# The attention's output projection: one full float32 product against three products of rounded and remaining parts

### What is the reference?

```python
h = h + _L0_attn_ref(_layernorm(h, axis=-1), ...)   # ends in the projection:
    z = jnp.einsum('bhqk,bkhm->bqhm', pattern, v)
    attn_out = jnp.einsum('bqhm,hmd->bqd', z, W_O) + b_O
...
    y_tok = y.reshape(E * cap, Dx)[didx]             # read back rows
    out = (cw[:, None] * y_tok).reshape(N, TOP_K, Dx).sum(axis=1)
```

### What was edited?

`wo` gives way to `wos`, a rounded part and a remainder of the weights; the weights are read into `raw`, and split on ScalarE and VectorE once, in step -2. ScalarE's copy of the outputs writes the rounded part of `zs`, and a new VectorE instruction, at the head of each step (for pair 2 ahead of the second round of keys), writes the remainder. Each projection has 18 float32r products in place of six float32 ones. The rows read back (`part`) lie over `kT` and `qT`, and loads of the expert weights into `raw` wait for the split and for the product of the value bias with `wo`.

```diff
-        wo = sb("wo", [128, HP, D])
+        wos = sb("wos", [128, 2, HP, D], f32r)
-        zs = sb("zs", [128, 2, HP, PT])
+        zs = sb("zs", [128, 2, 2, HP, PT], f32r)
+        wo = raw[:, 0:HP * D].rearrange("q (c d) -> q c d", c=HP)
-        part = sb("part", [PT, TOPK, PAIRS, D])
+        kflat = kT[:].rearrange("p a b c d -> p (a b c d)")
+        part = [f[0:PT, n:n + PAIRS * D].rearrange("q (p d) -> q p d", p=PAIRS) for f, n in ((kflat, 0), (qflat, 4 * D))]
...
-            sp.dma_start(wo[:], w_o).then_inc(ld_wo, 16)
+            sp.wait_ge(wlo_ready, 1)
+            sp.dma_start(wo, w_o).then_inc(ld_wo, 16)
...
             sp.wait_ge(wlo_ready, 3)
+            sp.wait_ge(wo_ready, 1)
+            sp.wait_ge(bo_done, 1)
             for j in range(2):
                 load_w13(j, j)
...
             def project(p):
                 pe.wait_ge(z_ready, p + 1)
+                if p == 0:
+                    pe.wait_ge(wo_ready, 1)
...
                 for c in range(HP):
-                    last = mm(ps[0:PT, 6, 0:D], zs[:, p % 2, c, :], wo[:, c, :], start=(c == 0), stop=(c == HP - 1))
+                    mm(ps[0:PT, 6, 0:D], zs[:, p % 2, 0, c, :], wos[:, 0, c, :], start=(c == 0), stop=False)
+                    mm(ps[0:PT, 6, 0:D], zs[:, p % 2, 0, c, :], wos[:, 1, c, :], start=False, stop=False)
+                    last = mm(ps[0:PT, 6, 0:D], zs[:, p % 2, 1, c, :], wos[:, 0, c, :], start=False, stop=(c == HP - 1))
...
-                A(zs[:, p % 2].rearrange("q h (i t) -> q i h t", i=2), ps[:, 4:6, 0:HP * TOK].rearrange("q i (h t) -> q i h t", t=TOK), ACT.Copy).then_inc(z_ready, 1)
+                A(zs[:, p % 2, 0].rearrange("q h (i t) -> q i h t", i=2), ps[:, 4:6, 0:HP * TOK].rearrange("q i (h t) -> q i h t", t=TOK), ACT.Copy).then_inc(zhi_ready, 1)
...
+                if s == -2:
+                    act.wait_ge(ld_wo, 16)
+                    A(wos[:, 0], wo, ACT.Copy).then_inc(wohi_ready, 1)
...
+            def outputs_lo(p):
+                dve.wait_ge(zhi_ready, p + 1)
+                V.tensor_tensor(zs[:, p % 2, 1].rearrange("q h (i t) -> q i h t", i=2), ps[:, 4:6, 0:HP * TOK].rearrange("q i (h t) -> q i h t", t=TOK),
+                                zs[:, p % 2, 0].rearrange("q h (i t) -> q i h t", i=2).bitcast(f32), ALU.subtract).then_inc(z_ready, 1)
...
             for s in range(-2, PAIRS + 1):
                 if s == PH - 1:
                     normalise(PH)
+                if in_pairs(s - 1) and s != PH - 1:
+                    outputs_lo(s - 1)
                 if in_pairs(s - 3):
                     place_rows(s - 3)
                 if in_pairs(s + 2) and s != PH - 2:
                     soften(s + 2)
+                if s == -2:
+                    dve.wait_ge(wohi_ready, 1)
+                    V.tensor_tensor(wos[:, 1], wo, wos[:, 0].bitcast(f32), ALU.subtract).then_inc(wo_ready, 1)
...
                 if s == PH - 2:
+                    outputs_lo(s)
                     keys(1, range(HP))
                     soften(s + 2)
```

More of the change, by code:

```diff
@@ L190, in vit_block @@
         sm_ready, exp_ready, p_ready = (sem(x) for x in ("sm_ready", "exp_ready", "p_ready"))
-        pt_ready, z_ready = (sem(x) for x in ("pt_ready", "z_ready"))
+        pt_ready, zhi_ready, z_ready, wohi_ready, wo_ready = (sem(x) for x in ("pt_ready", "zhi_ready", "z_ready", "wohi_ready", "wo_ready"))
         h2_ready, mv2_ready, scale2_ready, index_ready = (sem(x) for x in ("h2_ready", "mv2_ready", "scale2_ready", "index_ready"))
@@ L254, in load_part @@
             rows_ = parts[k * N + b * n * PT:k * N + (b + 1) * n * PT, :]
-            engine.dma_start(part[:, k, b * n:(b + 1) * n, :], rows_.rearrange("(p q) d -> q p d", q=PT)).then_inc(ld_part[k][b], 16)
+            engine.dma_start(part[k][:, b * n:(b + 1) * n, :], rows_.rearrange("(p q) d -> q p d", q=PT)).then_inc(ld_part[k][b], 16)
         @block.sync
@@ L1293, in add_part @@
                 dve.wait_ge(ld_part[k][b], 16)
-                return mark(V.tensor_tensor(base[:, some, :], base[:, some, :], part[:, k, some, :], ALU.add))
+                return mark(V.tensor_tensor(base[:, some, :], base[:, some, :], part[k][:, some, :], ALU.add))
             front = add_part(0, 0)
```

### What does the profiler show before the change?

How to read it: one execution, slowest core, us unless ns; L and a number is a source line. 1 busy time by engine, 2 the same in 40 slices (tenths; PEclk the granted TensorE clock), 3 DMA queues, 4 the chain that set the end, 5 groups by cost and what they waited for, 6 DMA issues and landing times.

```text
span 203.6 us, 4922 instructions
## 1 busy us (share of the span) xinstructions
PE 191.0 (94%) x1924; PEld 175.4 (86%) x1924; DVE 126.6 (62%) x383; ACT 92.3 (45%) x190; POOL 66.7 (33%) x106
## 2 busy tenths in 40 slices
PE   7888999999999998999999799999999999999981
PEld 2878899998998996989998584799999999999971
DVE  0267855876573055998896547568477477495283
ACT  2052640135454602284676416458657557553110
POOL 8641500103034000267668533520514514514000
PEclk9999999999999999999999969999999999999999
DMA  6999966006100000001001003096559669514553
GB/s 189 393 399 423 372 198 251 3 5 220 51 0 5 0 0 3 8 27 35 18 15 33 27 16 91 18 309 205 184 179 299 209 218 292 158 30 111 127 117 118
DMA packets 11813, 27.26 MB, mean 134 GB/s; under 512 B 3173, under 2 KB 7108, under 8 KB 10608
## 3 DMA queue, kind: packets, MB, share of 16 engines
q1 hardware_dynamic: 8976, 24.30, 35.4%
q0 software_dynamic: 2304, 2.21, 3.9%
q10 hardware_dynamic: 512, 0.46, 0.8%
HBM read 24.15 MB, written 5.77 MB: 147 GB/s over the span
## 4 chain that ended last, share of the span: by engine, by line
PE 65%; DMA 11%; DVE 10%; issue 5%; POOL 3%; ACT 2%; SPq 2%; POOLq 1%; DVEq 0%
PE ps L451 9%; PE ps L421 6%; PE ps L588 5%; PE ps L345 5%; PE ps L441 3%; DMA part<-parts 3%; DMA slots<-row,slot 2%; PE ps L428 2%; PE ps L399 2%; DMA parts<-qT,toke 2%; DMA xp<-patches 2%; PE ps L402 2%; PE ps L400 2%; PE ps L401 2%; PE ps L403 2%
## 5 line engine op out<-in xcount | busy, mean ns | idle before, releaser
L945 POOL DMA_INDIRECT parts<-qT,toke x12 | 17.2, 1431 | 35.2 <-ACT qT L822 33.3
L915 POOL DMA_INDIRECT slots<-row,slot x16 | 16.0, 1001 | 34.8 <-issue 22.0
L1244 DVE TENSOR_TENSOR v<-v,ps 128x246 f32<-128x246 f32 x32 | 12.5, 407 | 15.8 <-ACT v L810 15.8
L588 PE MATMUL ps<-xp,v 128*123 128x192 f32 x128 | 22.0, 326 | 0.0
L1165 DVE TENSOR_TENSOR wqkv<-raw,wqkv 128x1024 fp32r<-128x1024 f32 x16 | 19.5, 1222 | 3.9 <-ACT wqkv L749 3.2
L588 PEld LDWEIGHTS ps<-xp,v 128*123 128x123 f32 x128 | 20.6, 186 | 0.0
L451 PE MATMUL ps<-wo,zs 128*98 128x192 f32 x96 | 19.0, 353 | 0.8 <-ACT zs L715 0.8
L569 PE MATMUL ps<-zeA,wqkv 128*128 128x246 f32 x64 | 18.5, 290 | 0.0
L705 ACT ACTIVATE prob<-sm 128x588 f32<-128x588 f32 x8 | 5.7, 707 | 27.8 <-DVE sm L1004 27.8
L573 PE MATMUL ps<-zeA,wqkv 128*128 128x246 f32 x64 | 18.0, 281 | 0.2 <-DVE zeR L1239 0.2
L451 PEld LDWEIGHTS ps<-wo,zs 128*98 128x98 f32 x96 | 16.3, 177 | 2.1 <-ACT zs L715 1.1
(11 more groups left out here) (183 smaller groups left out, 487.7 us busy)
## 6 DMA issues: line engine op xcount, KB each, us to landing
raw<-w SPq DMA_DIRECT2D x8, 1025.0 KB, 6.3
xp<-w SPq DMA_DIRECT2D x8, 384.0 KB
xp<-patches SPq DMA_DIRECT2D x8, 294.0 KB, 5.1
raw<-w_qkv SPq DMA_DIRECT2D x3, 768.0 KB, 6.2
slots<-blank SPq DMA_DIRECT2D x8, 196.0 KB, 4.5
xp<-slots SPq DMA_DIRECT2D x8, 196.0 KB, 4.9
parts<-zeros SPq DMA_DIRECT2D x1, 1176.0 KB, 8.7
part<-parts SPq DMA_DIRECT2D x4, 294.0 KB
```

The source lines that it names most:

```text
L588: last = mm(ps[0:EROWS, 6 + r, 0:D], hT[:, j, jt, r * EROWS:(r + 1) * EROWS], w2s[:, j, jt, :], start=(jt == 0), stop=(jt == JT - 1))
L945: P.indirect_dma_start(parts, bass.IndirectOffsetOnAxis(toke[:, e, r:r + 1], 0), ye[0:EROWS, e % 2, r, :], None, bounds_check=TOPK * N + E ...
```

### How long did it take before?

| quantity | before |
|---|---|
| time, median of three | 206.94 us |
| profiled execution | 205.19 us, span 203.6 us, granted TensorE clock 0.99 |
| TensorE (PE) busy | 191.0 us, 94% of the span |
| VectorE (DVE) busy | 126.6 us, 62% |
| ScalarE (ACT) busy | 92.3 us, 45% |
| projection (L451) on the chain that ended last | 9% of the span |

### Did it help?

Run time went up by 1.5%.

The kernel after the change takes 208.55 us (median of 10 runs); the kernel before took 205.68 us beside it. The ratio is 1.0148, with a 95% interval of 1.0108 to 1.0189: about 3 us slower, which is inside the 2% that count as no change here, and clear of noise. The profiled execution took 209.1 us with a span of 207.3 us.

A forecast was written before the change was run, and what follows sets the result against it. TensorE was taken to bound the kernel where the change acts. Terms -4, +0.8, +1.6, +1.1 to 2.5 and +1.3 gave +0.8 to 2.2 us, less VectorE idle time used: 207.5 us, 8 in 10 between 203.8 and 211.2.

The forecast's parts named there:

- The 18 products save 0.5 us each, 4 us in all: TensorE's eight projections: 18 float32r products at 1.6 us in place of 2.1 us, about 0.5 us less each, 4 us.
- The remainder of pair 1 waits for the normalisation, 1.6 us: Pair 1's projection: VectorE normalises until 59.77, the remainder ends near 60.5, TensorE projected from 59.02; about 1.6 us of wait.
- The remainder of pair 5 waits for the weight split, 1.1 to 2.5 us: Pair 5's projection: weight split holds VectorE until 105.03; wait at least 1.1 us, up to 2.5 where TensorE arrives early.
- Pairs 6 and 7 add 0.5 and 0.8 us, which the shorter products return: Last two projections: the remainder adds 0.5 and 0.8 us, which the shorter products about return.
- The weights' split begins the pipeline 0.8 us later: At the start: splitting weights puts some 2.8 us ahead of the second softmax; the pipeline begins perhaps 0.8 us later.
- Reading back over keys and queries moves nothing: Rows read back, laid over keys and queries: claimed to move nothing.
- Slower only if a new wait lowers the clock: TensorE: ends near 212 us if a new wait lowers its granted clock; slower by over 2% had chance 0.12.

### Why was the prediction right, and where its terms were off?

The main cause of the 1.5% is the wait of TensorE for the remainder of the outputs on VectorE: in the trace TensorE stood idle for 4.83 us ahead of four projections until that remainder was formed, where the kernel before had one wait, of 0.83 us, for ScalarE's copy. With the remainder left out and all 18 products kept the kernel took as long as before (ratio 0.9988, against 1.0148 with it). With nothing left out, and only the remainder of two pairs moved forward in VectorE's order, the ratio fell to 1.0062.

The forecast was 207.5 us, no change within 2%, with a range of 203.8 to 211.2; measured were 208.55 us, a ratio of 1.0148. Both hold, the time in part by luck: the forecast started from 206.94 us, the median of three executions of the kernel before, and the median of ten is 205.68 us. The time is off by 1.05 us, but the difference between the kernels was put at 0.6 us and measured at 2.9 us. The sum was too small mainly because the products save less than it says. With the 2.9 us that they saved in the trace in place of 4, the same sum gives 1.9 to 3.3 us. By its steps:

- *The 18 products save 0.5 us each, 4 us in all.* This term was mis-sized. From the first product to the next instruction a projection at full clock took 2.00 to 2.04 us before and 1.68 to 1.70 us after. The spacing of 0.09 us was right (18 x 0.09 = 1.6, and up to 0.08 more to the next instruction). The price of before was the main mistake: 2.1 us counted the end of the last product, which overlaps the work behind it. Seven projections saved 0.30 to 0.36 us each, and the last one, at a granted clock of 0.53 before and 0.50 after, 0.57 (3.68 to 3.11): 2.9 us together.
- *The remainder of pair 1 waits for the normalisation, 1.6 us.* Shown: TensorE was idle for 1.48 us, until the remainder was formed.
- *The remainder of pair 5 waits for the weight split, 1.1 to 2.5 us.* Shown: 1.51 us. The argument was that VectorE is nearly full there; in the kernel after it has no idle time in the two steps ahead. Moving the remainders of pairs 1 and 5 ahead of the normalisation and the split cut these waits to 0.46 and 0.53 us and gave back 0.9% of the time.
- *Pairs 6 and 7 add 0.5 and 0.8 us, which the shorter products return.* Pair 6 waited 0.50 us, pair 7 1.34 instead of 0.83 (0.51 more, not 0.8). The kernel after was 2.16 us behind the kernel before ahead of both and 2.22 us behind both, so the return holds.
- *The weights' split begins the pipeline 0.8 us later.* In the trace the first transposition of probabilities was 0.81 us later, but 0.28 of that was there before the split, so its own share is about 0.5 us. Moved one step later, the split gave 0.47 us back at that point and kept it to the last projection.
- *Reading back over keys and queries moves nothing.* With the loads and the overlay of the change, float32 products, and the weights' split moved one step later, the ratio to the kernel before was 1.0028 (0.9985 to 1.0070).
- *Slower only if a new wait lowers the clock.* The waits of 1.48 and 1.51 us (pairs 1 and 5) did not: the granted clock read 1.00 from 52 to 61 us and from 106 to 113 us. Around the last projection, where it was 0.79 before, it read 0.57, and the kernel after fell 1.0 us further behind there. The wait ahead alone does not set it: with the remainder left out the last projection came after 1.40 us of idle time and the clock stayed at 1.00. So part of what that kernel won in its trace is the clock.
- *What no term held*: the scatter of the experts' rows. It took 6.59 us to land instead of 5.08, TensorE waited 1.25 us for the rows, and the lag rose from 3.2 to 4.7 us by the first down product (the experts' second product). It ate the gain of the cheaper products too: with the remainder left out TensorE waited 2.19 us for the rows, and the kernel was 2.9 us ahead of the kernel before where the first rows are put in place, and 0.5 us ahead at the first down product.

In the trace these add up: 0.8 us at the start, 4.0 us of waits more than before, and 2.9 us saved by the products make 1.9 us, near the lag of 2.2 us behind the last projection; 1.0 us at the lower clock and 1.5 us at the scatter come on top, and 0.9 us go again in the last combination.

The cause of the longer landing stays open. It is 5.1 to 5.3 us in the traces of four kernels with float32 products, where TensorE waited at most 0.38 us for the rows, and 6.3 to 6.7 us in those of four with float32r products, where it waited 0.94 to 2.19 us. The first of two weight loads beside it was issued 1.13 to 1.15 us ahead of the last scatter in seven of the eight traces, and 2.31 us in the one with the remainder left out, so their order in time does not tell the two groups apart. No run changed the scatter or these loads, so what makes the difference was not shown. The Trainium skill, in "DMA: Bandwidth & Descriptors", section "SWDGE vs HWDGE vs iDMA", has each DMA engine go around among its queues, and gives GpSimd's transfers a different one from SyncE's; in the traces of both kernels SyncE's loads of expert weights, 1,025 KB each, are issued in the same microseconds as GpSimd's scatters, but no run here shows how they share.

### What carries over to other kernels?

A cheaper product that needs one more operand brings the queue of the engine that makes that operand onto the path. Look at that engine's timeline at the very moment the product would start: here an instruction of 0.77 us, on an engine that was busy for 62% of the span before, cost 1.5 us twice, because it stood behind a normalisation and a weight split that nobody waited for yet. Place the new instruction ahead of work with slack, and price the saving from start to next start, not by the busy time of the group.

### What did the runs show of the hardware that was not expected?

- At a granted clock of 1.00 eighteen float32r products of 192 columns took 1.68 to 1.70 us, six float32 ones of the same shape (12 instructions in the trace) 2.00 to 2.04 us: three rounded products for about 0.84 of the time of one in float32.
- Idle stretches of 1.48 and 1.51 us on TensorE left the granted clock at 1.00. Over the eight microseconds around the last projection it read 0.79 with an idle stretch of 0.83 us ahead, 0.57 with one of 1.34 us, and 1.00 with one of 1.40 us.
- The same scatter of rows landed in 5.1 to 5.3 us in four traces and in 6.3 to 6.7 us in four others, and the two groups are those with the projection in float32 and in float32r. Why is not shown.
